# A mixture-of-experts layer on one core: one extra expert tile laid out ahead instead of two

**Profiler page.** One profiled execution on the slowest core, in us unless ns is written; L12 is line 12 of the kernel. 1 busy time (PEld: TensorE's weight loads), 2 busy tenths in 40 slices (PEclk: granted clock), 3 DMA queues, 4 the chain that ended last, 5 costly groups with the idle time before them and its releaser, 6 DMA issues.

```text
span 289.0 us, 6718 instructions
## 1 busy us (share of the span) xinstructions
PE 275.3 (95%) x1800; PEld 198.3 (69%) x1800; DVE 175.6 (61%) x513; ACT 158.8 (55%) x409; POOL 189.2 (65%) x177
## 2 busy tenths in 40 slices
PE   8899959899999999999999999999999999979995
PEld 6674756677777777777777777777777554467773
DVE  4839944799766556656655665665777361144352
ACT  1448505667777677677677667677766333201111
POOL 1295754777777777777777777776747419999200
PEclk9959979999999999999999999999999999989999
DMA  6898611898898898989988888899710159750012
GB/s 216 308 382 257 242 54 31 257 331 261 285 294 277 290 305 282 275 301 285 278 296 258 267 282 281 278 273 337 226 58 26 45 198 412 243 168 20 29 33 70
DMA packets 28183, 65.11 MB, mean 225 GB/s; under 512 B 6308, under 2 KB 13756, under 8 KB 28160
## 3 DMA queue, kind: packets, MB, share of 16 engines
q1 hardware_dynamic: 20384, 48.42, 50.8%
q0 software_dynamic: 7776, 16.41, 17.8%
HBM read 59.26 MB, written 11.14 MB: 244 GB/s over the span
## 4 chain that ended last, share of the span: by engine, by line
PE 86%; DVE 9%; DMA 2%; ACT 1%; issue 1%; SPq 0%; DVEq 0%
PE ps_four L1122 27%; PE ps L1151 14%; PE ps L1150 10%; PE ps_four L1214 7%; PE ps_four L1108 5%; PE ps L1132 5%; PE ps L1250 4%; DVE one_hots L741 2%; PE ps_four L1082 2%; PE ps_four L1234 2%; PE ps_four L1048 2%; PE ps L1037 2%; PE ps L1259 2%; DVE one_hots L751 1%; DMA x_slab<-in_x 1%; PE ps L1091 1%
## 5 line engine op out<-in xcount | busy, mean ns | idle before, releaser
L454 POOL DMA_INDIRECT digits<-table,gcol x66 | 69.0, 1046 | 27.4 <-issue 20.2
L460 POOL DMA_INDIRECT picks<-y,scol x66 | 68.1, 1032 | 25.7 <-ACT y L588 16.5
L1122 PE MATMUL ps_four<-w_split,xT_both 128*128 128x352 f32 x396 | 82.2, 342 | 1.4 <-ACT xT_both L569 1.4
L1122 PEld LDWEIGHTS ps_four<-w_split,xT_both 128*128 128x128 f32 x396 | 62.4, 188 | 23.5 <-issue 22.9
L796 DVE TENSOR_TENSOR w_split<-w_ring,w_split 128x704 fp32r<-128x704 f32 x66 | 58.5, 886 | 1.2 <-ACT w_split L563 0.5
L788 DVE SCALAR_TENSOR_TENSOR act<-ps_four,digits,sg 128x176 f32<-128x176 f32 x64 | 25.6, 400 | 51.1 <-ACT sg L575 48.0
L563 ACT CAST w_split<-w_ring 128x704 fp32r<-128x704 f32 x66 | 51.8, 785 | 0.0
L588 ACT COPY y<-ps 128x256 f32<-128x256 f32 x66 | 24.6, 373 | 43.3 <-PE ps L1151 43.3
L1151 PE MATMUL ps<-w_slab,aT 48*128 48x256 f32 x132 | 45.9, 428 | 0.0
L1150 PE MATMUL ps<-w_ring,aT 128*128 128x256 f32 x132 | 39.7, 382 | 0.0
L1151 PEld LDWEIGHTS ps<-w_slab,aT 48*128 48x128 f32 x132 | 19.4, 184 | 21.9 <-issue 21.9
(11 more groups left out here) (165 smaller groups left out, 333.2 us busy)
## 6 DMA issues: line engine op xcount, KB each, us to landing
w_ring<-in_w SPq DMA_DIRECT2D x66, 480.0 KB, 4.0
w_slab<-in_w SPq DMA_DIRECT2D x66, 48.0 KB, 5.1
picked_rows<-picks SPq DMA_DIRECT2D x4, 768.0 KB, 4.4
back_b<-picks SPq DMA_DIRECT2D x4, 768.0 KB, 5.6
digits<-table,gcol POOLq DMA_INDIRECT x66, 4.7
picks<-y,scol POOLq DMA_INDIRECT x66
x_slab<-in_x SPq DMA_DIRECT2D x4, 256.0 KB, 3.3
table<-tab_slab POOLq DMA_DIRECT2D x1, 1024.0 KB, 9.0
```

The lines of the kernel that those rows point to most:

```text
L454: pool.indirect_dma_start(out=rows[:, r, :], out_offset=None, in_=table, in_offset=bass.IndirectOffsetOnAxis(ap=gcol[:, r:r + 1], axis=0), ...
L460: pool.indirect_dma_start(out=picks, out_offset=bass.IndirectOffsetOnAxis(ap=scol[:, k % 8:k % 8 + 1], axis=0), in_=y[:, k % 4, :], in_off ...
L1122: ins = mm(ps[2 + k % 2][:, 0:2 * F], rr(a[:, k % 2, h * P:(h + 1) * P]), rr(b[:, k % (2 if b is w_lo else 4), h * 2 * F:(h + 1) * 2 * F]) ...
```

**Timings so far.**

| | us |
|---|---|
| median of 3 runs | 290.29 |
| lowest, highest | 289.41, 291.33 |
| the profiled execution's own time | 290.86 |
| its span, first to last instruction | 289.0 |
| TensorE matmuls busy | 275.3 (95%) |
| VectorE (DVE) busy | 175.6 (61%) |
| ScalarE (ACT) busy | 158.8 (55%) |
| GpSimd (POOL) busy | 189.2 (65%) |

**Task.**

```
xn  = layernorm(x)
out = x + attention(xn) + moe(xn)

attention: q, k, v = xn @ W + b; 8 heads of 32; linear attention in chunks,
           with a per-head decay and a state carried from chunk to chunk
moe:       scores = softmax(xn @ gate_w.T)            # 64 experts
           w, ids = top_k(scores, 6); w = w / sum(w)
           routed = sum over the 6 experts of w * down_e(silu(g_e) * u_e)   # F = 176
           shared = ws_down(silu(sg) * su)                                  # F = 352
           moe    = routed + shared
```

**Change tried.**

`EXTRA` becomes 1, so 65 tiles are laid out ahead and the loop takes any further one. The step of the second token list goes out of `LISTED`. `pieces_at` keeps the six pieces of the one extra tile, now behind steps 1 to 6 of the first eight; no piece stands in the last pass. All ranges that are written with `EXTRA` or `TILES` shorten by one: the last pass of every engine, the loads of extra experts, the fetches, and the steps after which the late loads of the shared weights are released.

```diff
-EXTRA = 2
+EXTRA = 1
...
-        LISTED = (8, 12)
+        LISTED = (8,)
...
-            pieces_at = {0: (extra_expert, 0), 1: (extra_base, 0), 2: (extra_expert, 1), 3: (extra_base, 1),
-                         4: (extra_select, 0), 5: (extra_place, 0), 6: (extra_hot, 0), 7: (extra_hot_rest, 0),
-                         8: (extra_select, 1), 9: (extra_place, 1), 10: (extra_hot, 1), 11: (extra_hot_rest, 1)}
+            pieces_at = {1: extra_expert, 2: extra_base, 3: extra_select, 4: extra_place, 5: extra_hot,
+                         6: extra_hot_rest}
             for k in range(8):
                 expert_dve(k, k, first=True)
-                piece, n = pieces_at[k]
-                piece(n, link)
+                if k in pieces_at:
+                    pieces_at[k](0, link)
...
                 expert_dve(E - RING + k, k, last=True)
-                if k in pieces_at:
-                    piece, n = pieces_at[k]
-                    piece(n, link)
```

**Effect.** The edit saved 1.2% of the run time.

The changed kernel took 287.09 us (median of 6 runs, 285.74 to 288.16), beside 290.72 for the kernel before in the same sets of runs (6 runs, 289.41 to 291.6). The ratio is 0.9877, with a 95% interval of 0.9848 to 0.9906. The forecast was 287.2 us, that is a ratio of 0.989, inside the interval.

A forecast was written before the change was run, and what follows sets the result against it. TensorE's own instruction stream was taken to set the pace over the expert tiles. 2.66 + 0.29 + 0.13 = 3.08 us off 290.86 gave 287.78 us, or 287.2 against the median; range 285.6 to 289.0.

The forecast's parts named there:

- (a): TensorE, last pass: the second extra tile's transposes and matmuls come off whole, one pipeline step, 2.66 us off.
- (b): TensorE, last pass: the second token list's eight one-column matmuls go, 0.29 us off, bounds 0.20 to 0.29.
- (c): Start of the expert tiles: no DVE piece follows tile 0, so tile 3's gate-and-up group shortens, 0.13 us off.
- (e): First extra tile's row gather: margin before its transposes shrinks from 1.2 to 0.9 us; zero cost, upper end 1.7 us.
- (d): Last pass: DVE's four pieces and extra ACT, POOL and SP work go, all beside TensorE's unbroken steps; counts nothing.
- Rival two: First extra tile's row gather arrives late, adding 0.3 to 1.7 us, say 288.2 us; chance 0.05.
- Rival one: TensorE's slow-clock stretch in the attention's first chunks is escaped (285.5 us, chance 0.09) or a second appears (288.9, 0.10).
- Rivals three and four: Half-rate clock reaches the shared expert from the seam: 290.5 us, chance 0.03; loop runs after all: 294 or more, 0.01.

The follow-up runs named there:

- The list alone: Eight one-column matmuls of a second token list, result unread, put back into step 12 of the changed kernel's last pass: 288.23 us, ratio 0.9903.
- the twelve filler matmuls: Twelve unread matmuls added to the changed kernel between the first and second chunk's scores, where TensorE waits for DVE: 287.12 us, ratio 0.9881.

**Why the prediction was right.**

**(a) and (b), the tile and its list.** Forecast 2.66 + 0.29 = 2.95, measured 2.94 between the profiles, and the same stretch repeats within 0.02 us in every execution. The list alone was 0.27. Some 0.02 of the 2.94 belongs to (c): the step of tile 5, behind the second DVE piece, was 2.69 in the earlier trace rows (63.82 to 66.51) and is 2.67 in the changed kernel's chain (63.22 to 65.89). The step that carried this, that TensorE's own stream sets the pace in the earlier trace rows, holds: nothing else became late in that stretch.

**(c), the piece behind tile 0.** Forecast 0.13. The price is right (1.29 against 1.16 to 1.17, and back to 1.29 with the piece), but what was missed is what comes late next: the gather of tile 4's rows, which took most or all of the gain back in five of eight profiles (9.73 to 9.81 and 10.02, for 9.75 and 9.76 before). The mean of the eight is 9.74, so of the 0.13 some 0.02 is left. The forecast asked only for the extra tile's gather (e) and not for those at the start.

**(d), (e), no cost.** Right: no step grew, and the extra tile's transposes follow without a gap at 219.34. Rival two, a late gather there, did not come.

**Rival one, the clock.** It was priced at 1.7 us and measured at 1.4 to 1.6 (36.20 to 36.32 against 34.71 and 34.77). The changed kernel's first profile escaped it, and its two repeats did not; the kernel before had it both times. The Trainium skill says, of the matmuls at a kernel's start, that the number of slow ones differs from run to run of one kernel ("TensorE: Matmul & The Clock Gate", What's actually happening). In the attention these profiles agree: the same twelve matmuls of the changed kernel took 1.53, 2.76 and 2.86 us. The forecast was right to read the change from the stretch that has no such stage in it.

**Rivals three and four.** The seam kept its full clock in all profiles of the change. The loop did not run, as the earlier trace rows said; run on purpose it costs 20 us, seven times a laid-out tile.

**The size.** Over the three sets the ratio is 0.9877, 0.9862 and 0.9924; the mean of the changed kernel's 20 runs in them is 287.49 us, that of all 68 runs of the kernel before 290.60, so 3.11 us, for 3.08 forecast. A single pair of profiles would have said 5.1. That the time came out within 0.1 us of the forecast's 287.2 is partly luck: the medians of the three sets lie 3.63, 3.98 and 1.87 us apart, and the forecast started from 290.29, a median of three runs that six runs put at 290.72. What carries the account is the stretch of the tiles, 2.94 us, with the 0.02 of the start. (The forecast's range, 285.6 to 289.0, is 0.1 above the 285.5 to 288.9 that it says it takes in; nothing rests on that.)

**What to carry to other kernels.**

Where the busiest engine's groups start at one fixed distance with no idle time between them, and what follows hangs on that engine too, work removed from its stream came off the end here at that distance, within 0.02 us. It pays to ask of work laid out for a rare case whether this input needs it; the price of being wrong is the serial path, here 20 us against 2.7. Compare two profiles stretch by stretch, and run the same kernel twice before a difference in a stage that the edit does not touch is believed. Before a stall is counted as gain, look at what arrives next.

**What the runs showed that was not expected.**

The gather of the empty extra tile landed in 2.1 us at the quiet end of the tiles; that of tile 4, with a full tile's rows and weight loads beside it, landed 7.06 us after the start of its issue, and how much of this is rows and how much loads was not separated. Behind a wait of 1.53 us on TensorE the granted clock fell to about half in seven of nine profiles, and these seven are 1.4 to 1.6 us longer in that stage than the two others, as much again as the wait. And the twelve filler matmuls on plain 4-byte floats are 24 records of some 0.12 us each, so such filler has to be counted in records.
